# A third store buffer for query halves, earlier scans and shared maxima, a later split of value group 0 and a later adjacency load

### What does this kernel compute?

```python
h = relu(layernorm(x))
q = h @ Wq.T + bq;  k = key @ Wk.T + bk;  v = value @ Wv.T + bv
scores = (q @ k.T) / sqrt(4096) * adj
scores = where(abs(scores) < 1e-5, -1e9, scores)
x = x + (softmax(scores) @ v) @ Wm.T + bm
h = relu(layernorm(x))
x = x + adj @ (h @ weight) + bias
```

### Which lines change?

Query halves get a third buffer (40 to 48 KB of the key region); group k uses buffer k modulo 3, and the key halves wait until group 5 is stored. On TensorE the first four key tiles no longer wait for all scans, and the maxima are turned and shared one or more output blocks earlier in the last query group. On ScalarE query(2, 3) comes ahead of bound_values(3), the first four key tiles ahead of query(7, 1), and the split of value group 0 behind keys 4 to 7. On VectorE the last lower_h comes behind all scans. On the sync queue the turning of value group 1 comes ahead of the load of adjacency tile 0.

```diff
@@ -39,6 +39,7 @@
 GT = 4
 NG = NT // GT
 CH = N // D
+QUERY_HOMES = 3
 HC = CH // 2
 SC = N // HC
 EARLY = 14
@@ -136,7 +137,7 @@
         hT_rows = [turned16(r, kb) for r, kb in ((KR, 0), (R, 16), (VR, 56), (VR, 48))]
         hT = [view(r, kb, 8, F16).rearrange("p (h a n) -> p h a n", h=2, a=DB) for r, kb in ((R, 16), (KR, 0), (KR, 8), (R, 16))]
         mhl = view(R, 24, 8, F16).rearrange("p (a h d) -> p a h d", a=DB, h=2)
-        qst = [view(R, kb, 8, F16).rearrange("p (s h a n) -> p s h a n", s=GT, h=2, a=DB) for kb in (64, 32)]
+        qst = [view(r, kb, 8, F16).rearrange("p (s h a n) -> p s h a n", s=GT, h=2, a=DB) for r, kb in ((R, 64), (R, 32), (KR, 40))]
         q32 = view(R, 40, 4, F32).rearrange("p (b n) -> p b n", b=2)
         u_b = view(R, 44, 2, F32)
         junk = [view(R, kb, 1, BF16) for kb in (46, 47, 72, 73)]
@@ -243,7 +244,7 @@
             "var_made", "std_made", "xn_made", "h_hi", "h_lo", "r_made")]
         hT_made, q_product, q32_made, q_hi, q_lo = [sem(n) for n in (
             "hT_made", "q_product", "q32_made", "q_hi", "q_lo")]
-        q_stored = [sem(f"q_stored{b}") for b in range(2)]
+        q_stored = [sem(f"q_stored{b}") for b in range(QUERY_HOMES)]
         keyT_made, key_hi, key_lo = [sem(n) for n in ("keyT_made", "key_hi", "key_lo")]
 
         value_loaded = [sem(f"value_loaded{b}") for b in range(5)]
@@ -329,7 +330,7 @@
             elif g == 1:
                 eng.wait_ge(q_product, DB * NG)
             elif g == 2:
-                eng.wait_ge(q_stored[1], 16 * NG // 2)
+                eng.wait_ge(q_stored[(NG - 1) % QUERY_HOMES], query_stores(NG - 1))
             elif g == 5:
                 eng.wait_ge(keyT_made, NT)
             else:
@@ -372,6 +373,9 @@
 
         def x_loads(k):
             return 16 * (k // 2 + 1 if k < 6 else 1)
+
+        def query_stores(k):
+            return 16 * (k // QUERY_HOMES + 1)
 
         def scan_home(k):
             return k if k < 2 else 0 if k % 2 == 0 else 2
@@ -419,7 +423,7 @@
                 sp.wait_ge(q_hi, DB * (k + 1))
                 sp.wait_ge(q_lo, DB * (k + 1))
                 sp.dma_start(q_scr[k * GT:(k + 1) * GT].rearrange("s p m -> p s m"),
-                             qst[k % 2].rearrange("p s h a n -> p s (h a n)")).then_inc(q_stored[k % 2], 16)
+                             qst[k % QUERY_HOMES].rearrange("p s h a n -> p s (h a n)")).then_inc(q_stored[k % QUERY_HOMES], 16)
             load_x_group(0)
             sp.dma_start(wm_s, wm.rearrange("(a p) d -> p a d", p=P)).then_inc(wvm_in, 16)
             load_x_group(1)
@@ -486,7 +490,7 @@
             sp.wait_ge(value_scanned, NG)
             load_values(0)
             store_queries(NG - 2)
-            sp.wait_ge(q_stored[0], 16 * NG // 2)
+            sp.wait_ge(q_stored[0], query_stores(NG - 2))
             for t in range(2):
                 load_query(t)
             turn_values(0)
@@ -498,8 +502,8 @@
             sp.wait_ge(r_made, NG)
             sp.wait_ge(hT_made, (NG - DMA_TURNED) * GT)
             sp.wait_ge(value_turned[TURNED_TO[0]], 16)
+            turn_values(1)
             sp.dma_start(tt[0], adj[rows(0), :]).then_inc(adj_in[0], 16)
-            turn_values(1)
             home_free(2)
             load_values(3)
             keep_adj(0, 0)
@@ -689,11 +693,13 @@
                 for o in range(DB):
                     pool.wait_ge(q32_made, DB * k + o + 1)
                     if o == 0:
-                        wait_from(pool, q_stored[k % 2], 16 * (k // 2))
-                    pool.tensor_copy(qst[k % 2][:, :, 0, o, :], q32[:, o % 2, :].rearrange("p (s n) -> p s n", s=GT)).then_inc(q_hi, 1)
+                        wait_from(pool, q_stored[k % QUERY_HOMES], query_stores(k) - 16)
+                    if k == 2 and o == 0:
+                        pool.wait_ge(weight_lo, 1)
+                    pool.tensor_copy(qst[k % QUERY_HOMES][:, :, 0, o, :], q32[:, o % 2, :].rearrange("p (s n) -> p s n", s=GT)).then_inc(q_hi, 1)
                     pool.wait_ge(q_hi, DB * k + o + 1)
-                    pool.tensor_tensor(qst[k % 2][:, :, 1, o, :], q32[:, o % 2, :].rearrange("p (s n) -> p s n", s=GT),
-                                       qst[k % 2][:, :, 0, o, :], ALU.subtract).then_inc(q_lo, 1)
+                    pool.tensor_tensor(qst[k % QUERY_HOMES][:, :, 1, o, :], q32[:, o % 2, :].rearrange("p (s n) -> p s n", s=GT),
+                                       qst[k % QUERY_HOMES][:, :, 0, o, :], ALU.subtract).then_inc(q_lo, 1)
             for k in range(NG):
                 split_queries(k)
 
@@ -795,7 +801,8 @@
             pe.wait_ge(weight_evacuated, item[0])
 
             SHARED_AT = {3: (2, 4, 5), NG - 1: (3, 2, 4)}
-            SHARED_AHEAD_OF = {3: DB - 1, NG - 1: DB - 2}
+            TURNED_AHEAD_OF = {3: 1, NG - 1: 0}
+            SHARED_AHEAD_OF = {3: DB - 1, NG - 1: 1}
 
             def query_products(k):
                 if k < DMA_TURNED:
@@ -807,7 +814,7 @@
                     pe.wait_ge(weight_hi, 1)
                     pe.wait_ge(weight_lo, 1)
                 for o in range(DB):
-                    if o == 1 and k in SHARED_AT:
+                    if k in SHARED_AT and o == TURNED_AHEAD_OF[k]:
                         pe.wait_ge(q32_made, DB * k)
                         turn_maxima(*SHARED_AT[k])
                     if k in SHARED_AT and o == SHARED_AHEAD_OF[k]:
@@ -841,7 +848,12 @@
 
 
             def turn_key(t):
-                if GT <= t < 2 * GT:
+                if t % GT == 0:
+                    pe.wait_ge(key_loaded[t // GT], 16)
+                if t < GT:
+                    pe.wait_ge(h_hi, (NG - 1 - DMA_TURNED) * GT + t + 1)
+                    pe.wait_ge(h_lo, (NG - 1 - DMA_TURNED) * GT + t + 1)
+                elif t < 2 * GT:
                     pe.wait_ge(q32_made, (NG - 1) * DB + t - GT + 1)
                 if t >= 2 * GT:
                     pe.wait_ge(key_hi, key_bank_user(t) + 1)
@@ -849,9 +861,6 @@
                 for a in range(DB):
                     last = pe.transpose(key_bank(t)[:, a * P:(a + 1) * P], key32[:, t, a * P:(a + 1) * P], ident32[:])
                 last.then_inc(keyT_made, 1)
-            pe.wait_ge(key_scanned, NG)
-            pe.wait_ge(h_hi, (NG - DMA_TURNED) * GT)
-            pe.wait_ge(h_lo, (NG - DMA_TURNED) * GT)
             for t in range(GT):
                 turn_key(t)
             query_products(NG - 1)
@@ -1113,9 +1122,9 @@
             query(2, 1)
             normalise(group(4))
             query(2, 2)
+            query(2, 3)
             bound_values(3)
             bound_root(3)
-            query(2, 3)
             for k in range(3, NG - 1):
                 upper_h(k + 1)
                 query(k, 0)
@@ -1152,14 +1161,15 @@
                     act.wait_ge(value_product, v + 1)
                     act.activation(VV[:, v, 0, :], value_bank(v), ACT.Copy, scale=VALUE_SCALE).then_inc(value_hi, 1)
             query(NG - 1, 0)
+            act.wait_ge(key_scaled, 1)
+            act.wait_ge(q_stored[2], query_stores(5))
+            upper_keys(range(GT))
             query(NG - 1, 1)
-            act.wait_ge(key_scaled, 1)
-            upper_keys(range(GT))
-            act.wait_ge(scales_made, 2)
             query(NG - 1, 2)
             query(NG - 1, 3)
+            upper_keys(range(GT, 2 * GT))
             split_upper(0)
-            upper_keys(range(GT, 2 * GT))
+            act.wait_ge(scales_made, 2)
 
 
             def cast_adj(tile, m):
@@ -1447,9 +1457,9 @@
             for k in range(3, NG):
                 query_step(k)
             scans(5)
-            lower_h(group(NG - 1))
             scans(7)
             scans(6)
+            lower_h(group(NG - 1))
             dve.wait_ge(key_scanned, NG)
             dve.wait_ge(value_bounded, NG)
             dve.tensor_reduce(mx[:, 2:4], kmx[:], AX_X, ALU.max).then_inc(maxima_made, 1)
@@ -1493,9 +1503,8 @@
                     dve.wait_ge(value_hi, v + 1)
                     dve.scalar_tensor_tensor(VV[:, v, 1, :], value_bank(v), VALUE_SCALE, VV[:, v, 0, :],
                                              ALU.mult, ALU.subtract).then_inc(value_lo, 1)
-            lower_keys(range(GT))
+            lower_keys(range(2 * GT))
             split_lower(0)
-            lower_keys(range(GT, 2 * GT))
 
 
             def check_adj(tile, m):
```

### What does the profiler show before the change?

How to read it: one execution, slowest core, us unless ns; L and a number is a source line. 1 busy time by engine, 2 the same in 40 slices (tenths; PEclk the granted TensorE clock), 3 DMA queues, 4 the chain that set the end, 5 groups by cost and what they waited for, 6 DMA issues and landing times.

```text
span 2066.0 us, 29198 instructions
## 1 busy us (share of the span) xinstructions
PE 2043.5 (99%) x11217; PEld 1112.4 (54%) x11217; DVE 1458.9 (71%) x2125; ACT 842.7 (41%) x1038; POOL 167.8 (8%) x136
## 2 busy tenths in 40 slices
PE   9999999999999999999999999999999999999999
PEld 4445444444444444444444444444444478888888
DVE  5886678787877787788778877787775864444443
ACT  4665454644554455445544554455443410000000
POOL 0560000000000000000000000000000101111110
PEclk9999999999999999999999999999999999999999
DMA  8977747665466546654665466645657445555550
GB/s 250 315 264 194 204 86 194 168 178 152 137 168 173 157 137 166 172 159 137 161 170 167 137 157 168 173 137 155 167 151 194 121 95 125 133 132 138 124 128 35
DMA packets 561842, 329.44 MB, mean 159 GB/s; under 512 B 489344, under 2 KB 489344, under 8 KB 557696
## 3 DMA queue, kind: packets, MB, share of 16 engines
q1 hardware_dynamic: 561792, 328.79, 58.9%
HBM read 139.99 MB, written 67.11 MB: 100 GB/s over the span
## 4 chain that ended last, share of the span: by engine, by line
PE 93%; DVE 3%; DMA 1%; ACT 1%; POOL 1%; issue 0%; SPq 0%; ACTq 0%; DVEq 0%; POOLq 0%
PE ps L893 32%; PE ps L904 31%; PE ps L980 19%; PE ps L957 4%; PE ps L884 3%; PE ps L742 1%; PE ps L749 1%; PE ps L823 1%; DMA work_region<-in_adj_dram 1%; DVE work_region L1356 1%; POOL work_region L695 0%; DVE stats L1333 0%; PE ps L850 0%; DVE kmx L1362 0%; DMA q_scr<-work_region 0%
## 5 line engine op out<-in xcount | busy, mean ns | idle before, releaser
L904 PE MATMUL ps<-key_region,work_region 128*128 128x512 f16 x3072 | 671.1, 379 | 0.0
L893 PE MATMUL ps<-value_region,work_region 128*128 128x512 f16 x3072 | 668.4, 379 | 0.6 <-DMA work_region<-work_region 0.6
L893 PEld LDWEIGHTS ps<-value_region,work_region 128*128 128x128 f16 x3072 | 300.4, 98 | 363.5 <-DMA work_region<-work_region 1.1
L904 PEld LDWEIGHTS ps<-key_region,work_region 128*128 128x128 f16 x3072 | 300.7, 98 | 362.7 <-issue 0.8
L1551 DVE SCALAR_TENSOR_TENSOR work_region<-ps,r_s,work_region 128x512 f32<-128x512 f32 x256 | 190.1, 749 | 153.6 <-PE ps L904 143.7
L1175 ACT ACTIVATE work_region<-work_region 128x1024 f32<-128x1024 f32 x128 | 134.8, 1053 | 352.6 <-DVE work_region L1518 352.6
L1723 DVE SCALAR_TENSOR_TENSOR work_region<-ps,sc,work_region 128x256 f32<-128x256 f32 (+3 forms) x112 | 84.0, 750 | 225.7 <-PE ps L980 225.7
L1524 DVE TENSOR_TENSOR work_region<-work_region 128x1024 f16<-128x1024 f32 x128 | 156.0, 1220 | 80.2 <-ACT work_region L1193 80.2
L980 PE MATMUL ps<-key_region,work_region 128*128 128x256 f16 x1792 | 198.2, 273 | 0.0
L980 PEld LDWEIGHTS ps<-key_region,work_region 128*128 128x128 bf16 x1792 | 175.3, 98 | 20.3
L1181 ACT ACTIVATE work_region<-work_region,nbias,sc 128x1024 f32<-128x1024 f32 x128 | 158.4, 1238 | 52.5 <-DVE nbias L1544 52.5
(11 more groups left out here) (167 smaller groups left out, 1458.4 us busy)
## 6 DMA issues: line engine op xcount, KB each, us to landing
work_region<-in_adj_dram SPq DMA_DIRECT2D x32, 2048.0 KB, 8.5
adj_scr<-work_region SPq DMA_DIRECT2D x128, 256.0 KB, 2.6
value_region<-in_L_gnn_key_dram SPq DMA_DIRECT2D x8, 1024.0 KB, 11.7
q_scr<-work_region SPq DMA_DIRECT2D x8, 1024.0 KB, 8.8
work_region<-q_scr SPq DMA_DIRECT2D x32, 256.0 KB, 8.0
work_region<-in_x_dram SPq DMA_DIRECT2D x32, 256.0 KB, 3.9
x_scr<-work_region SPq DMA_DIRECT2D x32, 256.0 KB, 2.5
h_scr<-work_region SPq DMA_DIRECT2D x32, 256.0 KB, 3.1
```

The costliest lines, as they stand in the source:

```text
L893: last = pe.matmul(bank(6 + b), pT[m][:, lh * (SC // P) + k, :], VV[:, (SC // P) * m + k, rh, :], start=(m == 0 and k == 0 and i == 0), st ...
L904: last = pe.matmul(bank(n % 4), qT[s[1]][:, lh, a, :], KT[:, rh, a, n * D:(n + 1) * D], start=(i == 0), stop=(i == 3 * DB - 1))
```

### How fast was the old version?

| | us |
|---|---|
| median of three runs (range) | 2066.52 (2064.88 to 2066.55) |
| the profiled execution, its own time | 2067.79 |
| span of the profile | 2066.0 |
| TensorE busy | 2043.5 (99%) |
| VectorE, ScalarE, GpSimd busy | 1458.9, 842.7, 167.8 |
| all waits of TensorE for another engine or a DMA (sum of the rows) | 16.5 |
| first adjacency row tile: load issued, time to landing | 169.3, 16.4 |
| span from 93 to 104 us: granted clock | 0.88 |
| span from 158 to 170 us: granted clock | 0.86 |

### What was predicted before the run?

TensorE, busy 2043.5 of 2066.0 us, was taken as the bound. Early savings of 4.7 us, 3.4 us left at the turnings, vanish in the late load's wait; 2066.5 + 5.5 = 2072 us, range 2063 to 2078.

### Faster or slower?

Run time stayed within half a per cent, up by 0.28%.

The kernel after took 2072.70 us in the median of 8 executions (2068.81 to 2074.63), the kernel before 2066.53 us (2064.71 to 2067.44, 8 executions). The ratio is 1.0028, with a 95% interval of 1.0018 to 1.0037: slower by 6.2 us. The profiled execution has a span of 2072.7 us, 6.7 us over that of before, and TensorE is busy for 2043.6 us, the same as before to 0.1 us. So the added time is waiting. (That execution took 2074.63 us by its own time and is the slowest of the eight. Its first query product starts at 53.07 us and that of before at 53.19 us, so places in these two traces can be compared as they stand. Both busy times hold some matmuls at a lower clock, behind the waits of 3.2 and 2.1 us before and behind those of 4.3 and 10.0 us after.)

The account below looks back on a forecast made before the run.

Parts of the forecast that it names:

- The first step: Whole kernel: TensorE, busy 2043.5 of 2066.0 us, sets the time; only shifts before 200 us reach the end, and whole.
- The second step: TensorE's waits for a query eviction and the last key scan: about 2.7 and 2 us saved, about 4.7 us in all.
- The third step: First value turning: splitting value group 0 behind a key batch (about 2.4 us on ScalarE) leaves about 3.4 of 4.7 us.
- The fourth step: First adjacency load, behind the second turning: starts at 183.9 us, takes some 8.5 us, lands at 192.4 us, 6.7 us later.
- a slightly quicker load: First adjacency load: somewhat quicker on idle queues, so 5.5 us lost is taken with a landing 6.7 us later.
- The last step: Adjacency check between key and value evictions: in-order VectorE and ScalarE pass the late landing on; TensorE's next key came 4.3 us after.
- The rival: Second turning and adjacency load: landing before about 182 us, 3.4 to 4.7 us saved, 2062 us; faster by over 0.2%: 0.18.

### Why was the prediction right, and where steps of it were not?

The forecast was 2072 us; the kernel took 2072.70 us. The mechanism was right; that the number came so close is in part luck, as told below. The main cause of the slower time is that the first adjacency load goes out behind the turning (a DMA transposition) of value group 1: with that one line put back ahead of the turning, the kernel took 2063.84 us, 8.9 us less. In the kernel before, the same line moved behind the turning and nothing else changed cost 8.7 us in the trace and 11.4 us in the median of four executions.

The first step, that TensorE sets the time and that a shift of it before 200 us reaches the end whole, was right. Its busy time is the same (2043.5 and 2043.6 us), its keys behind the check started 6.7 us later, at 196.67 instead of 189.99 us, and the span grew by 6.7 us.

The second step, that the earlier parts save about 4.7 us, 2.7 us at TensorE's wait for a query eviction and 2 us at its wait for the last key scan, was right in the sum and wrong in both terms. With the split of value group 0 and the adjacency load put back where they were and the rest of the change kept, the kernel took 2061.64 us, 5.2 us under its kernel before; the spans of the two profiled executions differ by 4.7 us (2066.0 and 2061.3 us). By the traces of these two, the products of the fifth query group began at 100.99 us instead of 104.57 us, 3.6 us sooner: the wait of 3.2 us became one of 1.2 us, and 24 matmuls there took 5.34 us instead of 6.76 us, as the granted clock between 93 and 104 us was 1.00 instead of 0.88. Taking away the second wait brought almost nothing: waits of 1.3 us for another query eviction and of 0.5 us for a query load stood in its place, and the first score chunk began 3.6 us sooner as well. Another 1.8 us that the forecast did not have came between the first two score chunks, where TensorE waited 0.9 us for keys instead of 2.1 us and kept its clock; 0.8 us of all this went again where the adjacency load landed. The kernel before:

```profile
158.24 2.75 PE L904 MATMUL ps<-key_region,work_region 128*128 128x512 f16 x12
...
166.12 3.37 PE L904 MATMUL ps<-key_region,work_region 128*128 128x512 f16 x12
```

The kernel with both moves put back:

```profile
154.64 2.76 PE L913 MATMUL ps<-key_region,work_region 128*128 128x512 f16 x12 [0.54 <-DMA work_region<-q_scr]
...
160.72 2.75 PE L913 MATMUL ps<-key_region,work_region 128*128 128x512 f16 x12
```

What GpSimd's 12.0 us of waiting for stores are worth of this is not shown, as no run took the third store buffer away alone.

The third step, that about 1.3 of those 4.7 us go again since the split of value group 0 now stands behind a key batch, was right in mechanism and sized too small. The first turning went out 2.2 us later than with the split put back (159.75 against 157.55 us), and with the load put back in both, the kernel with the late split took 2063.84 us against 2061.64 us. The forecast counted the later turning but not the clock: TensorE waits 4.3 us for that turning, and twelve matmuls behind it took 4.45 us instead of 2.75 us. Of the 1.5 us by which the second turning came later than put (179.46 instead of 178.0 us), 0.8 us were there at the first turning already (159.75 instead of 162.34 - 3.4 = 158.9 us); the rest came behind that wait.

The fourth step put the landing at 192.4 us, from a turning that holds the queue for 5.84 us and a load of 8.5 us. The check started at 192.33 us, but by luck, as the errors cancel: the turning was 1.5 us later than put, held the queue for 4.81 us, and the load took 8.0 us with only the end of the turning under way beside it. The forecast then took "a slightly quicker load" off once more and put the loss at 5.5 us instead of the 6.7 us that the terms gave. The trace shows 6.7 us, the medians 6.2 us; that deduction had no row behind it.

The last step, that the check hands the landing on to TensorE, was right. From the start of the check to TensorE's next keys it took 4.34 us before, 4.34 us after, 4.34 us with the load moved back in the kernel after (with and without the split moved back as well), and 4.33 us with the load moved late in the kernel before, while the start of the check itself moved between 179.6 and 194.5 us. VectorE and ScalarE work through their lists in order, so nothing behind a check that waits can be evicted. The Trainium skill ("TensorE: Matmul & The Clock Gate", the table at the head) calls these engines' queues strictly first in, first out; the traces agree, with ScalarE idle for 14.8 us behind the check while two value tiles and two keys became ready on TensorE.

The rival, that the turning holds the queue only briefly and the undisturbed load lands before 182 us, had half of it true: behind the turning the load took 8.0 instead of 16.4 us. But the turning held the queue for 4.81 us and came only when value group 1 was split, so the load went out 15.1 us later (184.33 instead of 169.27 us), and 8.4 us saved do not pay for that.

One idea of mine fell on the way. With the check one place further down in the order of VectorE and ScalarE, and the load as late as in the kernel after, I had expected 3 to 4 us back; the kernel took 2073.42 us against 2072.70 us of the kernel after, so nothing came back. TensorE did get one key pair and one value tile further, and then waited 10.0 us all the same. The two engines resume with a backlog (a split of 2.0 us on ScalarE and 2.35 us on VectorE among it), and letting TensorE run ahead does not shorten that. That the landing plus this backlog sets the time is what the rows suggest; no run took the backlog away.

### What carries over to other kernels?

Before a load is moved behind another order of the same queue, follow its landing to the instruction that waits for it, and ask what stands behind that instruction in its engine's order: a check becomes a barrier for everything behind it when its data are late. A load that goes out close behind other transfers may take twice as long (here 16.4 against 8.0 us) and still be worth issuing first. In a change of several moves, time them apart: here moves worth 5.2 us were hidden by one that cost 8.9 us and one that cost 2.2 us.

### What did the runs show of the hardware?

A long wait costs TensorE more than its length. Behind the waits of 4.3 and 10.0 us in the kernel after, the weight loads between its matmuls came 0.43 us apart instead of the 0.22 us that a matmul takes in the full stretches (twelve in 2.59 us), and the granted clock was 0.50 between 167.5 and 170.5 us: the lower of its two levels, 1.2 of 2.4 GHz. The timeline of the kernel after:

```profile
198.83 0.15 PEld L893 LDWEIGHTS ps<-work_region 128*128 128x128 f16 x1 [0.28 <-issue]
199.26 0.15 PEld L893 LDWEIGHTS ps<-work_region 128*128 128x128 f16 x1 [0.28 <-issue]
```

Twelve matmuls then took 4.23 to 4.45 us, 1.5 to 1.7 us over the 2.75 us of full clock. The Trainium skill ("TensorE: Matmul & The Clock Gate", "Wait — 56ns, not 53.3ns?") gives 426.7 and 215.7 ns between the starts of such matmuls at the two levels; the trace agrees with both. Waits of 1.2 to 1.4 us left the clock where it was. Near 2.1 us it went either way: in the kernel before, the keys and the twelve matmuls behind a wait of 2.08 us were slowed (3.37 us for the twelve); with both moves taken back, the twelve behind a wait of 2.05 us took 2.75 us.

The time to the same place at the start differs between executions on code that does not differ there. TensorE reached its first query product at 53.07 us in the kernel after and at 50.11 us in the run with the load alone moved back:

```profile
53.07 10.53 PE L830 MATMUL ps<-key_region,work_region 128*128 128x512 f16 x48 [0.68 <-ACT b_b L1085]
```

```profile
50.11 10.53 PE L830 MATMUL ps<-key_region,work_region 128*128 128x512 f16 x48 [0.68 <-ACT b_b L1085]
```

About half of these 3 us lie between 21 and 35 us, where the granted clock was 0.76 and 0.88; the other half lie in the first 32 matmuls, which took 17.04 and 15.49 us while the profile gives a granted clock of 1.00 in both. The 3 us are as large as some effects told of here, so places in two traces are best compared from a point that both have passed.
